# One record table with remainders carried over, transposed logit quarters, and an earlier first row for TensorE, in a graph layer with a top-1 expert layer

**Profiler page.** One profiled execution on the slowest core, in us unless ns is written; L12 is line 12 of the kernel. 1 busy time (PEld: TensorE's weight loads), 2 busy tenths in 40 slices (PEclk: granted clock), 3 DMA queues, 4 the chain that ended last, 5 costly groups with the idle time before them and its releaser, 6 DMA issues.

```text
span 1024.8 us, 14914 instructions
## 1 busy us (share of the span) xinstructions
PE 988.1 (96%) x4704; PEld 763.0 (74%) x4704; DVE 772.6 (75%) x1375; ACT 679.3 (66%) x856; POOL 289.2 (28%) x278
## 2 busy tenths in 40 slices
PE   6989999999999999999999999999999999898996
PEld 2447777777777777777777776778878778677996
DVE  4758797888788888888888889786967878356443
ACT  1237877777777777778777775876776776544442
POOL 7951012121212121212121212022232314056565
PEclk9999999999999999999999999999999999999999
DMA  9999989898989899989898988998897988453520
GB/s 355 369 355 375 345 307 374 303 373 296 377 302 367 304 360 315 368 301 377 298 372 304 368 298 316 373 336 314 300 334 260 334 319 300 148 144 101 142 79 26
DMA packets 100383, 307.15 MB, mean 300 GB/s; under 512 B 14114, under 2 KB 26789, under 8 KB 100307
## 3 DMA queue, kind: packets, MB, share of 16 engines
q1 hardware_dynamic: 92160, 289.84, 79.0%
q0 software_dynamic: 6560, 16.08, 4.2%
q10 hardware_dynamic: 1586, 0.29, 0.2%
HBM read 290.87 MB, written 16.33 MB: 300 GB/s over the span
## 4 chain that ended last, share of the span: by engine, by line
PE 72%; DVE 17%; ACT 4%; issue 3%; DMA 3%; POOL 1%; SPq 0%; DVEq 0%; POOLq 0%
PE agg L787 46%; DVE a_lo L571 10%; PE hb L818 9%; PE yb L898 6%; PE agg L798 5%; ACT a_hi L487 2%; DMA raw<-in_adj 2%; PE hb L853 2%; PE tb L831 2%; PE tb L808 1%; PE lb L862 1%; ACT rec L530 1%; DVE rec L708 1%; DVE st L697 1%; DVE rec L693 1%
## 5 line engine op out<-in xcount | busy, mean ns | idle before, releaser
L571 DVE TENSOR_TENSOR a_lo<-raw,a_hi 128x1024 fp32r<-128x1024 f32 x480 | 573.9, 1219 | 143.2 <-ACT a_hi L487 142.3
L487 ACT ACTIVATE a_hi<-raw 128x1024 fp32r<-128x1024 f32 x480 | 504.8, 1060 | 168.4 <-PE agg L787 95.1
L787 PE MATMUL agg<-a_hi,xw_hi 128*128 128x512 f32 x960 | 393.6, 410 | 5.2 <-DVE a_lo L571 4.8
L787 PE MATMUL agg<-a_hi,xw_lo 128*128 128x512 f32 x960 | 380.0, 396 | 0.0
L787 PE MATMUL agg<-a_lo,xw_hi 128*128 128x512 f32 x960 | 378.8, 395 | 0.0
L787 PEld LDWEIGHTS agg<-a_hi,xw_hi 128*128 128x128 f32 x960 | 181.1, 189 | 71.9 <-DVE a_lo L571 28.5
L787 PEld LDWEIGHTS agg<-a_hi,xw_lo 128*128 128x128 f32 x960 | 180.9, 188 | 45.2
L787 PEld LDWEIGHTS agg<-a_lo,xw_hi 128*128 128x128 f32 x960 | 181.3, 189 | 37.1
L461 POOL DMA_INDIRECT records<-rec,pos_b x64 | 99.9, 1561 | 199.3 <-DVE pos_b L747 184.7
L446 POOL TENSOR_TENSOR veps<-mv,eps 128x4 f32<-128x4 f32 x16 | 16.4, 1026 | 429.4 <-DVE mv L702 429.4
L563 ACT ACTIVATE eh<-hb,b1c 128x512 f32<-128x512 f32 x80 | 54.3, 686 | 53.9 <-PE hb L818 31.7
(11 more groups left out here) (129 smaller groups left out, 728.1 us busy)
## 6 DMA issues: line engine op xcount, KB each, us to landing
raw<-in_adj SPq DMA_DIRECT2D x512, 512.0 KB, 5.4
xb<-in_x SPq DMA_DIRECT2D x22, 256.0 KB, 5.5
recs<-records SPq DMA_DIRECT2D x40, 132.0 KB, 4.0
raw<-records SPq DMA_DIRECT2D x40, 132.0 KB, 2.1
recs<-in_x SPq DMA_DIRECT2D x10, 256.0 KB, 6.2
records<-zrec SPq DMA_DIRECT2D x16, 132.0 KB, 2.9
wd<-in_Wd POOLq DMA_DIRECT2D x4, 512.0 KB, 12.0
records<-rec,pos_b POOLq DMA_INDIRECT x64
```

Of the source, the lines that this page charges most:

```text
L487: nc.scalar.activation(a_hi[:, t % RING], raw[:, t % RAW], ACT.Copy).then_inc(adj_hi, 1)
L571: nc.vector.tensor_tensor(a_lo[:, t % RING], raw[:, t % RAW], a_hi[:, t % RING].bitcast(F32), ALU.subtract).then_inc(adj_lo, 1)
L787: mm = nc.tensor.matmul(agg[B % 2][:], wt[:, j, :], a[:, t % RING, q, :], start=(j == 0 and n == 0), stop=(j == TILES - 1 and n == 2))
```

**Timings so far.**

| | before |
|---|---|
| time, median of 3 | 1027.16 us (1027.01 to 1027.2) |
| the profiled execution | 1026.68 us, span 1024.8 us |
| PE busy | 988.1 us (96%) |
| DVE / ACT / POOL busy | 772.6 (75%) / 679.3 (66%) / 289.2 (28%) us |
| HBM read and written | 290.87 MB and 16.33 MB, mean 300 GB/s |
| chain that ended last | PE 72%, DVE 17%, ACT 4%, issue 3%, DMA 3% |

**Reference program.**

```python
# x: 8192 x 128, adj: 8192 x 8192, float32
xn = layernorm(x)
s = sigmoid(w)[:, None]
x = x + s * relu((adj @ xn) @ W_agg) + (1 - s) * xn
z = layernorm(x)
H = gelu(z @ W1 + b1)                  # 8192 x 512, exact gelu
probs = softmax(H @ Wg + bg)           # 8 experts
e = argmax(probs)
x = x + probs[e] * (H @ Wd[e] + bd[e]) # each row with its own expert
```

**Modification.** Four things are changed together.

- One table takes the records of both parts. The first part (now 11 blocks) gives only full tiles, 36 of them; the rows that are left over stay in the table, and the second part takes them with its own. That makes 72 tiles in 18 groups; the last of them is never needed and is left out, so the last group has three tiles. Three groups begin before tick 512 and 15 after it.
- The four partial sums of the logits (one per quarter of the hidden dimension) were added and turned by a matmul with a 0/1 matrix; now the block is transposed, and VectorE adds the quarters.
- VectorE normalises the first two tiles of unit 0 before it takes up unit 1; TensorE waits for either half of a unit by itself, and multiplies ones until then (13 matmuls).
- ScalarE does the skip term of block 0 ahead of the stream, and copies agg of block 0 at tick 33 instead of 35.

```diff
-PART_BLOCKS = ((0, 10), (10, 16))
+PART_BLOCKS = ((0, 11), (11, 16))
-PT = [(hi - lo) * TPB for lo, hi in PART_BLOCKS]
-ET = [n + E for n in PT]
+FULL_T = PART_BLOCKS[0][1] * TPB - E
+ET = [FULL_T, TILES - FULL_T + E]
+USED = ALL_T - 1
+ACT_AGG0 = 1
-START = [391, 412, 436, 476, 498, 506, 516, 531, 539, 547, 555, 563,
-         571, 579, 587, 595, 603, 611, 619, 627]
+START = [436, 498, 506, 516, 531, 539, 547, 555, 563,
+         571, 579, 587, 595, 603, 611, 619, 627, 635]
...
@@ load of the records, on SP
                         if g == FIRST_G[q]:
                             sp.wait_ge(rec_out, 16 * TPB * PART_BLOCKS[q][1])
-                            sp.wait_ge(filled, 16 * E * (q + 1))
                             sp.wait_ge(tab_done, q + 1)
-                            sp.wait_ge(zero_in, 16 * PARTS)
+                            if q == PARTS - 1:
+                                sp.wait_ge(filled, 16 * E)
+                                sp.wait_ge(zero_in, 16)
...
@@ ScalarE
             act.wait_ge(su_skip, 4)
+            for k in range(TPB):
+                skip(0, k)
...
-                b = block_at(t, ACT_AGG)
+                b = 0 if t == at(0, ACT_AGG0) else block_at(t, ACT_AGG)
+                if t == at(0, ACT_AGG):
+                    b = None
...
@@ VectorE, start
-                if 1 <= n <= UNITS:
-                    v = n - 1
-                    dve.wait_ge(su_rstd, n)
+                if n != 1 and n <= UNITS:
+                    v = max(n - 1, 0)
+                    dve.wait_ge(su_rstd, v + 1)
...
@@ VectorE, table of the tiles
-                    made(nc.vector.tensor_scalar(nti[:], cnt[:], float(P - 1), None, ALU.add))
+                    made(nc.vector.tensor_scalar(nti[:], cnt[:], float(P - 1 if end else 0), None, ALU.add))
...
-                    made(nc.vector.tensor_copy(run[:], starts_sb[:]))
+                    made(nc.vector.tensor_tensor(nt[0:1, :], nt[0:1, :], taken[:, 0:E], ALU.subtract))
+                    made(nc.vector.tensor_tensor(wt[:], nt[0:1, :], taken[:, 0:E], ALU.add))
+                    made(nc.vector.tensor_tensor(wt[:], wt[:], taken[:, 1:E + 1], ALU.subtract))
...
-                    made(nc.vector.scalar_tensor_tensor(ft[:, 0:n], ft[:, 0:n], float(P), et[:, 0:n],
-                                                        ALU.mult, ALU.add))
+                    made(nc.vector.tensor_scalar(ft[:, 0:n], ft[:, 0:n], taken[:, 0:1], float(P), ALU.add, ALU.mult))
+                    made(nc.vector.tensor_tensor(ft[:, 0:n], ft[:, 0:n], et[:, 0:n], ALU.add))
...
+                if i == 5 and not end:
+                    made(nc.vector.tensor_tensor(cum[:, 1, E:2 * E], cum[:, 1, E:2 * E], nt[0:1, :], ALU.subtract))
...
+                    made(nc.vector.tensor_tensor(taken[:, 0:E], cum[:, 1, E:2 * E], nt[0:1, :], ALU.min))
...
@@ VectorE, logits
-                    chained(nc.vector.tensor_tensor(
-                        lg[:], lb[:, 0:TPB * E].rearrange("p (k e) -> p k e", e=E), row(bgb), ALU.add))
+                    quarters = lb[:].rearrange("p (k h e) -> p k e h", k=TPB, h=HC)[:, :, 0:E, :]
+                    chained(nc.vector.tensor_reduce(lg[:], quarters, AX.X, ALU.add))
+                    chained(nc.vector.tensor_tensor(lg[:], lg[:], row(bgb), ALU.add))
...
@@ TensorE
+            pe.wait_ge(ones_done, 1)
+            for _ in range(WARM):
+                nc.tensor.matmul(hb[0][:].rearrange("p (k c) -> p k c", c=P), ones[:],
+                                 ones[:].unsqueeze(1).to_broadcast([P, TPB, P]), start=True, stop=True)
             for n in range(UNITS):
-                pe.wait_ge(su_xn, (n + 1) * 2)
-                pe.wait_ge(su_xn_pool, (n + 1) * 2)
                 for t in range(n * CPU, (n + 1) * CPU):
+                    pe.wait_ge(su_xn if t % CPU == 0 else su_xn_pool, (n + 1) * 2)
...
-                        mm = nc.tensor.matmul(lb[:, k * E:(k + 1) * E], part[:, k * P:(k + 1) * P], sel[:],
-                                              start=True, stop=True)
+                        mm = nc.tensor.transpose(lb[:, k * P:(k + 1) * P], part[:, k * P:(k + 1) * P], idn[:])
```

More of the change, by code:

```diff
@@ L33 @@
 AHEAD = RAW // CPU
+WARM = 13
 EPS = 1e-5
@@ L46 @@
 ALL_T = sum(ET)
-REGION = max(PT) * P + P
+REGION = N + P
 ZERO_ROW = E * REGION
@@ L143, in earlier, with build @@
     return max((i for i in range(g) if slots[i] == slots[g]), default=None)
-def build(nc, x, adj, w, W_agg, W1, b1, Wg, bg, Wd, bd, ident, rank, pick, lower, starts, tiles, rowid, out):
+def build(nc, x, adj, w, W_agg, W1, b1, Wg, bg, Wd, bd, ident, rank, lower, starts, tiles, rowid, out):
     with ExitStack() as ctx:
@@ L163, in build @@
         wg = sb("wg", [P, HC, QUAD])
-        sel = sb("sel", [P, E])
         b1c = sb("b1c", [P, HC])
@@ L221, in build @@
         ecol = sb("ecol", [1, ALL_T], I32)
-        fill = sb("fill", [1, PARTS * E], I32)
+        fill = sb("fill", [1, E], I32)
+        taken = sb("taken", [1, E + 1])
+        wt = sb("wt", [1, E])
         recs0 = sb("recs0", [P, 2, GT, REC])
@@ L246, in build @@
         part = h_f[:, 0, :]
-        table = [nc.dram_tensor(f"records{q}", (ROWS, REC), F32).ap() for q in range(PARTS)]
+        table = nc.dram_tensor("records", (ROWS, REC), F32).ap()
         agg = [bank("agg0"), bank("agg1")]
@@ L255, in build @@
         smalls = [(s, w), (wagg, W_agg), (idn, ident), (wg, Wg), (b1c, b1), (bgb, bg),
-                  (rnk, rank), (sel, pick), (starts_sb, starts), (run, starts), (tvec, tiles), (rows_i, rowid)]
+                  (rnk, rank), (starts_sb, starts), (run, starts), (tvec, tiles), (rows_i, rowid)]
         small_in = sem("small_in")
         low_in = sem("low_in")
+        ones_done = sem("ones_done")
         consts_done = sem("consts_done")
@@ L319, in build, with rec_landed, sums_sent @@
         y_out = [sem(f"y_out{i}") for i in range(len(ysum))]
+        def rec_landed(g):
+            return 16 * (GT * R_USE[g] - (ALL_T - USED if g == NG - 1 else 0))
+        def sums_sent(i):
+            return 16 * (GT * Y_SLOT.count(i) - (ALL_T - USED if Y_SLOT[NG - 1] == i else 0))
         def last_hidden(n):
@@ L363, in _ @@
                     nc.sync.dma_start(xb[:, 0], x[:, b]).then_inc(xs_in, 16)
[L364 to L371, removed]
+                e = t - closed(PARTS - 1, SP_ZERO)
+                if 0 <= e < E:
+                    if e == 0:
+                        sp.wait_ge(fill_done, 1)
+                    to = sp.value_load(fill[0:1, e:e + 1], min_val=e * REGION, max_val=(e + 1) * REGION - P)
+                    nc.sync.dma_start(table[bass.ds(to, P), :], zrec[:]).then_inc(filled, 16)
                 for g in range(NG):
@@ L388, in _ @@
                     i = g * GT + k
+                    if i >= USED:
+                        continue
                     of = sp.value_load(row0[0:1, i:i + 1], min_val=0, max_val=ZERO_ROW)
-                    nc.sync.dma_start(recs[R_SLOT[g]][:, k, :], table[q][bass.ds(of, P), :]
+                    nc.sync.dma_start(recs[R_SLOT[g]][:, k, :], table[bass.ds(of, P), :]
                                       ).then_inc(rec_in[R_SLOT[g]], 16)
             for i in range(len(ysum)):
-                sp.wait_ge(y_out[i], 16 * GT * Y_SLOT.count(i))
+                sp.wait_ge(y_out[i], sums_sent(i))
         @block.gpsimd
         def _(pool):
+            nc.gpsimd.memset(ones[:], 1.0).then_inc(ones_done, 1)
             nc.gpsimd.memset(expo[:], -0.5).then_inc(consts_done, 1)
             nc.gpsimd.memset(eps[:], EPS).then_inc(consts_done, 1)
-            nc.gpsimd.memset(ones[:], 1.0).then_inc(consts_done, 1)
             nc.gpsimd.memset(zrec[:], 0.0).then_inc(consts_done, 1)
@@ L404, in _ @@
             nc.gpsimd.memset(cum[:], 0.0).then_inc(consts_done, 1)
+            nc.gpsimd.memset(taken[:], 0.0).then_inc(consts_done, 1)
             pool.wait_ge(consts_done, 7)
@@ L438, in _ @@
             pool.wait_ge(low_done, 2)
-            for q in range(PARTS):
-                nc.gpsimd.dma_start(table[q][ZERO_ROW:ZERO_ROW + P, :], zrec[:]).then_inc(zero_in, 16)
+            nc.gpsimd.dma_start(table[ZERO_ROW:ZERO_ROW + P, :], zrec[:]).then_inc(zero_in, 16)
             for t in range(CHUNKS, END):
@@ L456, in _ @@
                 if b is not None:
-                    q = max(i for i in range(PARTS) if PART_BLOCKS[i][0] <= b)
                     pool.wait_ge(pos_done, b + 1)
@@ L461, in _ @@
                         nc.gpsimd.indirect_dma_start(
-                            table[q][:, :], bass.IndirectOffsetOnAxis(ap=pos_b[:, b % 2, k:k + 1], axis=0),
+                            table[:, :], bass.IndirectOffsetOnAxis(ap=pos_b[:, b % 2, k:k + 1], axis=0),
                             rec[:, b % 2, k, :], None).then_inc(rec_out, 16)
@@ L465, in _ @@
                     for k in range(GT):
-                        if t == START[g] + EX_OUT[k]:
+                        if t == START[g] + EX_OUT[k] and g * GT + k < USED:
```

(40 more changed lines are left out.)

**After the run.** Run time went down by 2.4%.

The changed kernel takes 1002.44 us (median, 1001.41 to 1005.07), the kernel before, measured beside it, 1027.18 us: a ratio of 0.9761 with a 95% interval of 0.9741 to 0.9781. The prediction was 1001 us.

What follows compares the result with a forecast made beforehand. The prediction took TensorE to bound the kernel where the change acts. Its terms, -14.7 - 6.5 - 3 - 4 - 1 + 0.5, gave about -28.7 us, taken as -26 for DMA: 1001 us, range 994 to 1009.

Steps and rivals of the forecast that it cites:

- a discount for DMA: Whole sum: DMA will swallow some of the gain of about 28.7 us, so 26 us is taken.
- three groups fewer in the stream: Stream of adj: it loses three expert groups at 6.82 us each, about 20.5 us saved.
- the stall behind a group's records: Loads of adj: the chain's 5.15 us wait behind a record load should go with groups thinned out, -4 us.
- logits by transposes: Each block: eight TensorE records become four, saving 0.45 us per block, about -6.5 us; VectorE has slack for the reduction.
- longer tail, longer last table: Behind the last block: one more group of three tiles, about +5.8 us; three more small operations for the table, +0.5 us.
- agg of block 0 copied sooner: Probably block 0: TensorE's 4.5 us wait for ScalarE's copy, moved two ticks forward, gives -3 us.
- start: Start: first rows about 2.3 us sooner, but TensorE runs dry at about 14 us and meets the old schedule: -1 us.
- TensorE bounds the stream, so its work counts almost in full: Stream: TensorE is busy in nearly every slice, so work taken from it counts almost in full; DMA has a little room.
- the rival that the stream is bound by DMA: Stream: three groups fewer give nothing, the tail costs 5.8 less 3 at block 0: about 1030 us; chance of slower 0.02.

**Why the prediction was right, and where its steps were not.**

The forecast of 1001 us came out 1.4 us from the measured 1002.44. The sum behind it was 28.7 us, taken down to 26 with a discount for DMA; the spans differ by 24.4 us. The number is closer than its parts: three terms were too large by 8.8 us together, and what the logits, the padding and the stall gave beyond the forecast made up for 4.2 of these. That much of the agreement is luck.

The main cause of the gain is that nine of the 80 expert tiles are gone. It shows in two places. With nothing changed but three groups of four tiles moved out of the stream of adj, the kernel before passed from block 10 to block 15 in 274.52 instead of 295.42 us, 20.9 us less; but its tail became 21.5 us longer, and the kernel took 1028.3 us, a ratio of 1.0007 to before. The changed kernel has the same groups in the stream and a tail only 6.1 us longer, since one group of three tiles comes in there and not three of four. With the one table, the new start and the new work at block 0, but the old logits, it took 1012.28 us: 16.0 us less than with the groups merely moved. The second cause is the transposed logits: with them alone put back the changed kernel took those 1012.28 us, 9.4 us more by the ratios.

| step, in us | predicted | measured |
|---|---|---|
| three groups fewer in the stream | -20.5 | -16.2 |
| the stall behind a group's records | -4 | -4.7 |
| no padding written in the stream (put down to it, not tried alone) | not seen | -1.8 |
| logits by transposes | -6.5 | -8.2 in the stream |
| longer tail, longer last table | +5.8 and +0.5 | +6.1 |
| agg of block 0 copied sooner | -3 | 0 (one run) |
| start | -1 | +0.5, not told from 0 or -1 |
| sum | -28.7 | -24.3 |

- **TensorE bounds the stream, so its work counts almost in full.** Right for most of it. Moving three groups from the stream to the tail left the kernel at a ratio of 1.0007 to before, so the rival that the stream is bound by DMA and a group in it nearly free falls. But "almost" was a fifth: without the stall a group cost 5.4 us in the stream, against 6.82 us from one group to the next in the tail. This term was too large, by 4.3 us; the prediction allowed for it only by a discount at the end, which it put down to DMA. With the three groups out, TensorE was busy 18.6 us less between blocks 10 and 15 but idle 2.4 us more. In a block without groups some 17.5 of the 52.3 us of the chain run through ScalarE and VectorE and not through TensorE. How much of the term was DMA and how much VectorE isn't settled; over the whole kernel TensorE's wait for VectorE's a_lo grew from 4.8 to 15.8 us, but only 3.0 of these 11.0 us lie between blocks 10 and 15.
- **The stall** (a load of records that holds up the pieces of adj behind it; -4). Right in mechanism and size. One queue carries the pieces of adj and the records of the groups; the load of a group stood there until an earlier group's output had been sent, from 862.33 to 873.43 us, and the ring of pieces ran dry. With the fourth group ten ticks sooner and nothing else changed the gap was gone, and the kernel took 1023.02 us, 0.45% less. It is gone in the changed kernel too.
- **The tail** (one group of three tiles more, and three more operations for the last table). Right: its groups still follow each other after 6.79 us, and the tail became 6.1 us longer, where 5.8 and 0.5 had been forecast.
- **Logits** (four records per block instead of eight; VectorE has slack for the added reduction). The saving on the records was right, two other parts were missed. Eight weight loads took 1.01 us and four 0.55 us: 0.46 us per block, as forecast. But the products around them also run closer (24 in 5.49 instead of 5.60 us), which gives another 0.50 us per block. With every transpose done twice the pace stayed at 5.49 and the block at 52.11 us, so the pace goes with the matmuls by the 0/1 matrix; by what means is open. And VectorE had no slack where the reduction stands: from the first operation on the logits to the one behind the addition it took 0.46 us instead of 0.13, and this lies in the chain, so 0.33 us of each block were given back (with the old logits it is 0.14 us again). Together a block became 0.62 us shorter.
- **Agg of block 0** (ScalarE's copy two ticks sooner, -3). This step failed. It took a wait of the busiest engine, 4.5 us, for time of the kernel. With ScalarE's work at block 0 put back, the wait was 4.9 us long, GpSimd's first work for block 5 stood at 342.91 us, as without it, and the one run took 1001.36 us. Between 70 and 82 us the experts' weights are loaded beside adj, DMA moves 410 GB/s and is the bound, and whatever TensorE gains it spends waiting for pieces.
- **The start** (rows 2.3 us sooner, of which 1 us was to remain). That the early first row would be eaten was right; of the 1 us nothing shows, though it is too small for these times: with the start put back the kernel took 1002.42 us. TensorE ran dry from 14.7 to 18.6 us, as foreseen, and its granted clock fell to a mean of 0.76 between 16 and 20 us, which wasn't; block 1 began at 68.47 us instead of 66.68 with the old start. In the profile with the new start and ScalarE's old work at block 0 the granted clock stayed at 1.00 and block 1 began at 66.48 us; by the end of block 1 it and the changed kernel stood within 0.01 us of each other. DMA, full behind block 0, hid the loss as it hid the gain.

The groups' size, the copy at block 0 and VectorE's slack were missed for one reason: the prediction was right that TensorE bounds most of the stream, and took it for the bound everywhere. The first 15 us of block 1 belong to DMA, and in each later block there is a part that VectorE and ScalarE pace.

**What to carry to other kernels.**

Moving work between two stages that the same engine bounds gains nothing; taking it out does (1028.3 us with three groups moved, 1012.28 us with nine tiles gone as well). An idle time on the busiest engine is worth something only if the engine isn't going to wait for data right behind it: look at the DMA share and at the next waits of that very stretch. Loads that wait for results should not stand in the queue that feeds the main stream; the 4.7 us here came from one number in a schedule. When a small matmul reloads 128 columns of weights for 8 columns of output, count the weight loads, and take fewer, wider instructions; then look whether the operation that this adds elsewhere lies in the chain.

**What the runs showed that was not expected.**

- Eight fp32 records of 8 columns, each behind a full weight load, take 1.01 us, eight transposes of 128 columns 0.99 us: the width of the moving operand doesn't show at all. The Trainium skill ("TensorE: Matmul & The Clock Gate", "Back-to-back issue gap") says that in a stream of weight loads and matmuls both set the spacing together; these runs show only that the width has no part in it here, and don't show the load's part by itself.
- The products of the stream, unchanged themselves, follow each other, at the same place of a block, after 5.60 / 24 = 0.233 us in every run with the 0/1 matmuls and after 5.49 / 24 = 0.229 us with the transposes, whether four or eight of these stand in the block.
- With 13 multiplications of ones ahead of them, the weight loads of TensorE's first fp32 records follow each other after 0.43 us; in the kernel before they were 0.85 us apart until 15.45 us. The granted clock of that stretch reads 1.00 in both profiles, so it doesn't show that the ones did this by way of the clock. After 3.84 us of idleness the granted clock was 0.76 in the mean of the next stretch; in another profile, after 3.10 us of idleness, it was 1.00.
- A reduction of 0.2 us that was added on VectorE, busy 75% of the time in the kernel before, lay in the chain of the blocks of the stream and cost 0.33 us each time.
